# Attention scores in two sets of banks, roots as GpSimd powers, and a new order of the work around them

**Trace summary.** The page is one execution under the profiler, slowest core; times in us unless marked ns, Lnnn a source line. Parts: engine busy times, 40 slices in busy tenths (PEclk is TensorE's granted clock), DMA queues, the critical chain, the costliest instruction groups (busy, mean ns, idle before and its releaser), DMA issues.

```text
span 90.9 us, 2087 instructions
## 1 busy us (share of the span) xinstructions
PE 69.6 (77%) x616; PEld 51.5 (57%) x619; DVE 51.1 (56%) x173; ACT 47.7 (52%) x118; POOL 40.2 (44%) x71
## 2 busy tenths in 40 slices
PE   4996955999499987608996678999969699997000
PEld 1364433667376754103432557999959599996000
DVE  0016669758377269993160473776871878876100
ACT  0523555564688651738302598787881797632000
POOL 6004600001100003744057778678778777857720
PEclk9999999579999999975579999999999999999975
DMA  1999999920000000023201122110100000100000
GB/s 15 314 298 437 397 440 440 425 101 0 0 0 0 11 4 0 0 82 105 57 0 33 30 55 48 35 44 18 50 1 25 26 29 18 48 24 0 1 0 0
DMA packets 4664, 8.20 MB, mean 90 GB/s; under 512 B 906, under 2 KB 3732, under 8 KB 4400
## 3 DMA queue, kind: packets, MB, share of 16 engines
q1 hardware_dynamic: 3120, 6.53, 19.0%
q0 software_dynamic: 960, 1.07, 4.9%
q10 hardware_dynamic: 576, 0.50, 1.9%
HBM read 7.50 MB, written 1.52 MB: 99 GB/s over the span
## 4 chain that ended last, share of the span: by engine, by line
PE 41%; DVE 13%; ACT 11%; DMA 10%; issue 9%; POOL 6%; DVEq 3%; ACTq 2%; SPq 1%; POOLq 0%
PE ps L910 12%; PE ps L902 9%; DMA xs<-in_x 6%; PE ps L734 5%; PE ps L779 3%; DMA zl<-token_rows,idx 3%; PE ps L758 3%; DVE nm L491 3%; PE ps L795 3%; ACT pay L381 2%; DVE sh L494 2%; POOL out L287 2%; DVEq L719 2%; ACT t L407 2%; DVE st L457 2%
## 5 line engine op out<-in xcount | busy, mean ns | idle before, releaser
L279 POOL DMA_INDIRECT zl<-token_rows,idx x15 | 15.5, 1032 | 8.5 <-DVE idx L659 4.3
L734 PE MATMUL ps<-filler 128*128 128x512 bf16 x44 | 14.8, 494 | 4.7 <-POOL nmr L262 3.3
L287 POOL DMA_INDIRECT out<-fin,idx x15 | 15.1, 1007 | 5.5 <-issue 4.3
L910 PE MATMUL ps<-w2s,hts 128*128 x120 | 16.0, 277 | 1.1 <-issue 0.8
L902 PE MATMUL ps<-zts,w1c 128*128 128x128 f32 x120 | 16.1, 277 | 0.8 <-DVE zts L679 0.8
L910 PEld LDWEIGHTS ps<-w2s,hts 128*128 128x128 f32 x120 | 14.5, 192 | 1.6 <-issue 1.6
L902 PEld LDWEIGHTS ps<-zts,w1c 128*128 128x128 f32 x120 | 14.6, 191 | 1.3 <-DVE zts L679 1.0
L687 DVE TENSOR_TENSOR hs<-ps,pbs 128x512 f32<-128x512 f32 x15 | 10.2, 683 | 4.0 <-issue 2.1
L413 ACT ACTIVATE hts<-hs 128x512 f32<-128x512 f32 x15 | 9.3, 621 | 5.0 <-DVE hs L687 3.6
L734 PEld LDWEIGHTS ps<-filler 128*128 128x128 bf16 x46 | 5.0, 119 | 11.3 <-issue 4.4
L400 ACT COPY w1c<-w1s 128x512 f32 x15 | 9.2, 613 | 3.7 <-PE ps L902 3.6
(11 more groups left out here) (128 smaller groups left out, 96.8 us busy)
## 6 DMA issues: line engine op xcount, KB each, us to landing
w1s<-in_w SPq DMA_DIRECT2D x1, 2048.0 KB, 11.4
w2s<-in_w SPq DMA_DIRECT2D x1, 2048.0 KB, 15.8
xts<-in_xt SPq DMA_DIRECT2D x2, 256.0 KB, 5.0
xs<-in_x SPq DMA_DIRECT2D x2, 256.0 KB, 6.0
b2b<-in_b SPq DMA_DIRECT2D x1, 512.0 KB, 6.8
token_rows<-pay SPq DMA_DIRECT2D x1, 393.0 KB, 4.1
zl<-token_rows,idx POOLq DMA_INDIRECT x15, 2.5
out<-fin,idx POOLq DMA_INDIRECT x15, 2.2
```

What stands on the lines that cost most here:

```text
L279: nc.gpsimd.indirect_dma_start(out=zl[:, n % LANES, :], out_offset=None, in_=rows, in_offset=bass.IndirectOffsetOnAxis(ap=idx[:, n:n + 1], ...
L287: nc.gpsimd.indirect_dma_start(out=out_rows, out_offset=bass.IndirectOffsetOnAxis(ap=idx[:, n:n + 1], axis=0), in_=fin[:, n, :], in_offset ...
L734: mm(ps[:, bank, :], filler[:, 0:P], filler[:, :], start=True, stop=True)
L910: last = mm(ps[:, 4 + par, 0:D], hts[:, par, c * P:(c + 1) * P], w2s[:, bass.ds(e, 1), c * D:(c + 1) * D].rearrange("p a n -> p (a n)"), s ...
```

**Timings so far.**

| | us |
|---|---|
| time, median of 3 (92.06 to 93.05) | 92.2 |
| time of the profiled execution | 92.7 |
| its span | 90.9 |
| TensorE busy | 69.6 (77%) |
| VectorE busy | 51.1 (56%) |
| ScalarE busy | 47.7 (52%) |
| GpSimd busy | 40.2 (44%) |

**Computes.**

```python
def reference(x, ctx, Wq, Wk, Wv, Wo, bo, centroids, gamma, beta, W1, b1, W2, b2):
    # x (2, 512, 128), ctx (2, 32, 128), 16 heads of 8; W1 (8, 512, 128), W2 (8, 128, 512)
    x = x + attention(layernorm(x), ctx, Wq, Wk, Wv, Wo, bo)    # causal mask, 32 keys
    z = layernorm(x)
    expert = argmax(z @ centroids.T, axis=1)                    # one of 8 per row
    alpha = sigmoid(sum(z * centroids[expert]))
    h = (z - mean(z)) * rsqrt(var(z) + 1e-5) * gamma[e] + beta[e]
    y = z + relu(h @ W1[e].T + b1[e]) @ W2[e].T + b2[e]         # e: the expert of the row
    return x + alpha * y + (1 - alpha) * z
```

**Patch.** The scores of a tile become two products of 64 rows by 256 columns where they were four of 32 by 128, and even and odd tiles use different pairs of banks. The products that bring x into y are made ahead of the loop for tiles 0 to 2, in its first turn for 3 to 5, and after the last scores for 6 and 7. Each inverse root, which was a logarithm and an exponential on ScalarE and a Newton step of four instructions on GpSimd, becomes one GpSimd power with -0.5; the second layernorm's are taken for 3, 3 and 2 tiles where they were for 6 and 2. The copy of the turned weights of tile 6, and the second half of that of tile 7, move from ScalarE to VectorE. The order on ScalarE, VectorE, TensorE and GpSimd changes, and TensorE no longer waits for the roots (`s_nmr`) during the routing. The masks `vmask` and `heads` arrive with another input.

```diff
+ROOTS = ((0, 3), (3, 6), (6, 8))
+HH = H // 2
+KH = P // 2
...
-            def refine(out, u, rough, steps):
-                link(nc.gpsimd.tensor_tensor(steps[0], rough, rough, ALU.mult))
-                link(nc.gpsimd.tensor_tensor(steps[1], steps[0], u, ALU.mult))
-                link(nc.gpsimd.tensor_scalar(steps[2], steps[1], -0.5, 1.5, ALU.mult, ALU.add))
-                return nc.gpsimd.tensor_tensor(out, rough, steps[2], ALU.mult)
-            pool.wait_ge(s_pb, 16)
-            for b in range(B):
+            def to_minus_half(out, u):
+                power = half[:, 0:1]
+                if len(u.shape) == 3:
+                    power = power.unsqueeze(1)
+                return nc.gpsimd.tensor_tensor(out, u, power.to_broadcast(list(u.shape)), ALU.pow)
+            def scale_of(b):
+                t = slice(b * TB, (b + 1) * TB)
+                pool.wait_ge(s_ve, b + 1)
+                to_minus_half(rs[:, t], ve[:, t]).then_inc(s_rs, 1)
+            def add_bo(b):
+                pool.wait_ge(s_pb, 16)
                 pool.wait_ge(s_xt[b], 16)
                 nc.gpsimd.tensor_tensor(xtb[:, b * T:(b + 1) * T], xts[:, b * T:(b + 1) * T],
                                         pbs[:, PB["bo"]:PB["bo"] + 1].to_broadcast([P, T]), ALU.add).then_inc(s_xb, 1)
-                t = slice(b * TB, (b + 1) * TB)
-                pool.wait_ge(s_rough, b + 1)
-                refine(rs[:, t], ve[:, t], rough[:, t], [newton[:, k, t] for k in range(3)]).then_inc(s_rs, 1)
-            for k, (first, end) in enumerate(PARTS):
-                t = slice(first, end)
-                pool.wait_ge(s_u2, k + 1)
-                link(nc.gpsimd.tensor_scalar(less[:, t], mv2[:, t, 0], -1.0, None, ALU.mult))
-                pool.wait_ge(s_rough2, k + 1)
-                refine(r2[:, :, t], u2[:, :, t], rough2[:, :, t], [newton2[:, j, :, t] for j in range(3)]
-                       ).then_inc(s_r2, 1)
-                pool.wait_ge(s_r2, k + 1)
+            def roots(j):
+                t = slice(*ROOTS[j])
+                pool.wait_ge(s_u2, j + 1)
+                nc.gpsimd.tensor_scalar(less[:, t], mv2[:, t, 0], -1.0, None, ALU.mult)
+                link(to_minus_half(r2[:, :, t], u2[:, :, t]))
                 nc.gpsimd.tensor_tensor(nmr[:, t], less[:, t], r2[:, 1, t], ALU.mult).then_inc(s_nmr, 1)
+            def columns(k):
+                t = slice(*PARTS[k])
+                pool.wait_ge(s_oh, k + 1)
                 link(nc.gpsimd.tensor_tensor(sd2[:, t], u2[:, 1, t], r2[:, 1, t], ALU.mult))
+                nc.gpsimd.tensor_copy(pay[:, t, D + 1], mv2[:, t, 0])
                 link(nc.gpsimd.tensor_tensor(ratio[:, t], r2[:, 0, t], sd2[:, t], ALU.mult))
-                nc.gpsimd.tensor_copy(pay[:, t, D + 1], mv2[:, t, 0])
                 nc.gpsimd.tensor_tensor(pay[:, t, D + 2], r2[:, 0, t], mx[:, t], ALU.mult)
                 nc.gpsimd.tensor_tensor(pay[:, t, D], ratio[:, t], sd2[:, t], ALU.add).then_inc(s_paya, 1)
+            pool.wait_ge(s_half, 1)
+            scale_of(0)
+            add_bo(0)
+            add_bo(1)
+            scale_of(1)
+            roots(0)
+            roots(1)
+            columns(0)
+            roots(2)
+            columns(1)
...
             weigh(0)
+            copy_pt(0)
+            weigh(1)
             act.wait_ge(s_q, 3)
             nc.scalar.copy(qs[:, T:], ps[:, 6, :]).then_inc(s_qs, 1)
-            copy_pt(0)
-            weigh(1)
-            for n in range(NT - 2):
-                copy_pt(n + 1)
-                if n + 2 == TB:
-                    scale_of(1)
-                weigh(n + 2)
+            log_sums(0)
+            invert(0)
+            for n in range(1, 6):
+                copy_pt(n)
+                weigh(n + 1)
                 log_sums(n)
                 invert(n)
-            log_sums(6)
-            copy_pt(7)
-            invert(6)
-            def roots(k):
-                act.wait_ge(s_u2, k + 1)
-                t = slice(*PARTS[k])
-                nc.scalar.activation(lu2[:, :, t], u2[:, :, t], ACT.Ln).then_inc(s_lu2, 1)
-                act.wait_ge(s_lu2, k + 1)
-                nc.scalar.activation(rough2[:, :, t], lu2[:, :, t], ACT.Exp, scale=-0.5).then_inc(s_rough2, 1)
-            def make_z(k, tiles):
-                act.wait_ge(s_nmr, k + 1)
-                for n in tiles:
+            weigh(7)
+            copy_pt(7, slice(0, 2 * P))
+            for n in (6, 7):
+                log_sums(n)
+                invert(n)
+            def make_z(j):
+                act.wait_ge(s_nmr, j + 1)
+                for n in range(*ROOTS[j]):
                     last = nc.scalar.activation(pay[:, n, 0:D], y_of(n)[:, 0:D], ACT.Identity,
                                                 scale=r2[:, 1, n:n + 1], bias=nmr[:, n:n + 1])
-                last.then_inc(s_za, 1)
-            log_sums(7)
-            invert(7)
-            roots(0)
-            make_z(0, range(NT - 2))
-            roots(1)
-            make_z(1, range(NT - 2, NT))
+                return last
+            act.wait_ge(s_u2, 2)
+            make_z(0)
+            make_z(1).then_inc(s_za, 1)
+            make_z(2).then_inc(s_za, 1)
...
             def shift(n):
+                first = 2 * (n % 2)
+                score = ps[:, first:first + 2, 0:HH * KV].rearrange("p c (h k) -> p c h k", k=KV)
                 dve.wait_ge(s_s, n + 1)
-                nmn = nm[:, n, :].rearrange("p (c h) -> p c h", c=C)
+                nmn = nm[:, n, :].rearrange("p (c h) -> p c h", c=2)
                 link(nc.vector.tensor_reduce(nmn, score, X, ALU.max, negate=True))
                 if n >= 3:
                     dve.wait_ge(s_exp, n - 2)
-                nc.vector.tensor_tensor(sh[:, n % 3, :, :].rearrange("p (c h) k -> p c h k", c=C), score,
-                                        nmn.unsqueeze(3).to_broadcast([P, C, HC, KV]), ALU.add).then_inc(s_sub, 1)
+                nc.vector.tensor_tensor(sh[:, n % 3, :, :].rearrange("p (c h) k -> p c h k", c=2), score,
+                                        nmn.unsqueeze(3).to_broadcast([P, 2, HH, KV]), ALU.add).then_inc(s_sub, 1)
+            def copy_pt(n, cols=slice(0, C * P)):
+                dve.wait_ge(s_t, n + 1)
+                dve.wait_ge(s_o, n - 1)
+                nc.vector.tensor_copy(pt[:, n % 2, cols], turned(n, cols)).then_inc(s_pt, 1)
...
             variances(0)
             shift(0)
+            shift(1)
             spread_v()
-            shift(1)
+            shift(2)
+            apply(0)
             stats(1)
-            shift(2)
+            shift(3)
             variances(1)
-            for n in range(3, NT):
+            apply(1)
+            stats2(0)
+            for n in range(4, 7):
                 shift(n)
-                apply(n - 3)
-                if n >= 4:
-                    stats2(n - 4)
+                apply(n - 2)
+                stats2(n - 3)
+            shift(7)
+            copy_pt(6)
             apply(5)
             stats2(4)
+            copy_pt(7, slice(2 * P, C * P))
+            dve.wait_ge(s_st2, 3)
+            link_all(*[moments(n) for n in range(3)])
+            variances2(0)
             apply(6)
             dve.wait_ge(s_y, 6)
-            link_all(top_score(0), nc.vector.bn_stats(st2[:, 5, :], y_of(5)[:, 0:D]))
-            link_all(is_top(0), *[moments(n) for n in range(3)])
+            link_all(nc.vector.bn_stats(st2[:, 5, :], y_of(5)[:, 0:D]), top_score(0))
+            link_all(*[moments(n) for n in range(3, 6)], is_top(0))
+            variances2(1)
             apply(7)
-            link_all(top_code(0), *[moments(n) for n in range(3, 6)])
+            link_all(top_code(0))
             link_all(first_top(0))
             onehot(0)
-            variances2(0)
             dve.wait_ge(s_y, 7)
             link_all(nc.vector.bn_stats(st2[:, 6, :], y_of(6)[:, 0:D]))
             moments(6)
             dve.wait_ge(s_y, NT)
-            link_all(top_score(1), nc.vector.bn_stats(st2[:, 7, :], y_of(7)[:, 0:D]))
-            link_all(is_top(1), moments(7))
+            link_all(nc.vector.bn_stats(st2[:, 7, :], y_of(7)[:, 0:D]), top_score(1))
+            link_all(moments(7), is_top(1))
+            variances2(2)
             link_all(top_code(1))
...
                 if n == 1:
                     pe.wait_ge(s_qs, 2)
-                if n >= 1:
-                    pe.wait_ge(s_sub, n)
-                for c in range(C):
-                    r = slice(c * KV, (c + 1) * KV)
-                    last = mm(ps[:, c, 0:P], qs[r, n * P:(n + 1) * P], kblk[r, b, :, :].rearrange("p h k -> p (h k)"),
-                              start=True, stop=k > 0)
+                if n >= 2:
+                    pe.wait_ge(s_sub, n - 1)
+                for g in range(2):
+                    r = slice(g * KH, (g + 1) * KH)
+                    last = mm(ps[:, 2 * (n % 2) + g, 0:HH * KV], qs[r, n * P:(n + 1) * P],
```

(125 more changed lines are left out.)

7 lines of the change are left out of this document (removed).

**Outcome.** Run time went down by 6.7%.

| | before | after |
|---|---|---|
| time, median of 4, us | 92.37 (92.06 to 93.05) | 86.54 (85.69 to 87.05) |
| ratio | | 0.933, 95% interval 0.923 to 0.943 |
| profiled execution, its time | 92.7 | 87.05 |
| its span | 90.9 | 85.3 |
| first maxima start | 8.89 | 8.47 |

The change is 6.7% faster. The span loses 5.6 us: -0.2 up to the second exponential, 1.9 from there to the last product onto y (20.99 to 19.11), 3.6 from there to the first gather (11.94 to 8.31), and 0.3 in the loop over the slots (44.41 to 44.16).

A forecast was written before the change was run, and what follows sets the result against it. The prediction took ScalarE's own work per tile to bound the attention loop, and the write and index paths to the gather to bound the routing: 92.2 - 3.3 - 3.7 = 85.2 us, range 83.0 to 88.5.

The forecast's parts named there:

- The routing's term: From the last product onto y to the first gather: 4.0 us estimated gain, taken as 3.7.
- two roads to the gather: Routing: after the change the write puts the gather near 42.3 us, and the index path ends near 42.5.
- The write's road: Routing: last two z tiles done by 38 us, then the write's 4.1 us puts the gather near 42.3.
- The loop over tiles: Attention loop: at most 4.0 us of VectorE's and ScalarE's idle time mostly goes; 3.3 us counted as gain.
- ScalarE's own work as the new limit: Attention loop: as the dependences go, ScalarE's own work per tile becomes the limit; 3.3 us counted for the loop.
- The two sets of banks: Attention loop: with the rerouted roots, take away most of VectorE's 2.6 us for scores and ScalarE's 1.4 for roots.
- The rival, a slow power: GpSimd powers at 4 us each delay the first softmax 3 us and queue into the write: 95 us; slower, chance 0.05.
- The filler: Routing: filler may run on into the gather's arrival, so 3.7 us taken where 4.0 was estimated.

**Why the prediction was right, and which terms were not.**

**The main cause, shown.** The kernel went from 92.37 to 86.54 us chiefly because inverse roots no longer hold up what waits for them, in two places. In the routing the last rows' z tiles stood on ScalarE behind six other z tiles and two rounds of logarithm and exponential, and the write of those rows and the indices, which waited for the same roots through TensorE's filler, together released the gather that starts the expert loop. With the second layernorm's old roots put back into the changed kernel, in two groups, the gather came 1.58 us later; with the powers kept but taken for 6 and 2 tiles instead of 3, 3 and 2, it came 1.83 us later and the time was 88.36 us. So the split in three is what carries this part, and not the power by itself: without the split the power for six tiles takes 2.28 us and holds back all six. Whether the old roots in three groups would have done as well was not tried. In the attention loop, putting back only the second batch's old roots cost 1.38 us. These two make 3.0 of the 5.6 us of span; of the rest, 2.0 us lie in the routing and were not tried alone (below). The times of the two kernels with old roots, 89.84 and 89.14 us, went up by more than 1.58 and 1.38 us, since their slots also took 1.9 and 1.3 us longer, mostly for another reason, told at the end.

**The direction and the size.** The forecast was 85.2 us in a range of 83.0 to 88.5; 86.54 is inside. The routing's term came out, by errors that cancelled; the loop's was twice too large.

**The routing: 3.7 us forecast, 3.6 found, by a partly wrong road.** The forecast held that two roads to the gather had to open, the index products, which stood behind filler, and the last write. That reading stands: in the kernel before the write landed at about 45.3 us and the indices were ready at 45.51, and with its filler freed alone it took 91.85 us beside 91.78, because the write still held the gather. In the changed kernel the indices are ready at 39.93, 1.2 us before the gather, and the write decides. The filler's price had a part that the forecast didn't name: TensorE stood idle 3.27 us for the roots, its granted clock was 0.50 from 40 to 46 us, and eight filler products took 3.59 us where twelve take 2.75 us at 1.00.

The write's road was forecast as 3.95 us from the start of the last product onto y to the last z tiles done, 4.1 to landing and 0.2 to the gather. Measured were 5.27 us, 0.4 more to the last `pay` value, 2.1 to landing and 1.0 to the gather. The 4.1 was the row of the 393 KB write; the one that is waited for has 131 KB. The z tiles were late because of GpSimd: the last power starts at 35.29 although its variances were there at 34.1, behind the columns of the first six tiles. The landing was priced 2.0 us too high and the rest 2.5 us too low; that the two nearly cancel is luck.

Where the 3.6 us were won, in us:

| | kernel before | changed, old roots put back in 2 groups | changed |
|---|---|---|---|
| last product onto y to last `pay` value | 7.66 | 6.68 | 5.14 |
| from there to the gather | 4.28 | 3.21 | 3.17 |

From the second column to the third is what the roots give as tried. The 1.0 us between the first two in the upper row was not tried alone; the changed order on VectorE, which all experiments on the changed kernel kept, is the likely cause, since it gives the first six variances before the last product onto y ends (32.08 against 32.83) where they came after it (34.97 against 34.55). The lower row is mostly the landing of the small write, 3.1 to 2.1 us; why it lands faster stays open.

**The loop over tiles: 3.3 us forecast, 1.7 found.** This is the term that was mis-sized. The forecast added up the idle time that VectorE had for scores and ScalarE for the roots, 4.0 us, and took most of it as gain. That idle time did go, all but 0.7 us, and the loop's gain was half of it. Over half of VectorE's part, 1.48 of 2.6 us, stood ahead of the second exponential, a stretch that got no shorter; and the one long pause, for the second batch's roots, is worth the 1.38 us that putting it back cost. Two things were left out:
- The turn, from one tile's mix to the next, became longer: 2.2 to 2.5 us, mostly 2.34, where the middle turns of the kernel before, but for the one with the pause, took 1.9 to 2.1. The changed order puts the product onto y of a tile at the end of its own turn, so that mix, logarithm, exponential, weighing, statistics, product and the next mix form one ring. With the product put one mix later the turn took 2.19 us and this stretch 0.55 us less. The forecast named ScalarE's own work as the new limit; that is 1.9 us a tile, and it was not the limit in either order.
- The start gave back what the second set of banks brought. The first exponential's inputs were ready at 9.9 us, but a small copy stands before it in ScalarE's queue and waits until 11.63 for a product that TensorE now makes later; the exponential starts at 11.71 where it started at 10.67. This was read from the two timelines and not tried.

```profile
11.63 0.17 ACT L335 COPY pbs<-ps 128x8 f32<-128x8 f32 x1 [1.48 <-PE ps L851]
11.71 0.72 ACT L342 ACTIVATE pr<-sh,rs 128x512 f32<-128x512 f32 x1
```

**The two sets of banks** were forecast to remove VectorE's waits turn by turn. With one set the kernel took 87.74 us, 1.2 us more, and nearly all of it (1.1) lay before the second exponential; from there to the last product onto y took 19.16 us where it took 19.11. In the new order the scores of later tiles are issued when the shift before is done anyway.

**The price of the scores.** In the chains of waits the 64-row products take 0.63 us of TensorE per tile (four instructions) where the 32-row ones took 0.43 (eight). That ate most of what the residual's products gave back by leaving the loop: there the two products onto y took 0.66 us a tile together (0.43 and 0.23), and the one that is left takes 0.43 to 0.50. The Trainium skill, page TensorEngine Tiling (Array Packing), section Gotcha 1: PSUM Pressure, says that different row tiles cannot access the same PSUM bank at the same time. By that rule four 32-row products need four banks, and two sets of them would fill all eight of the kernel's `ps`; 64-row products are what lets a tile's scores live in two. No run here shows the rule; the trace shows the price of the wider products, 0.2 us a tile.

**The rival, a slow power.** The forecast's way to a slower kernel was a GpSimd power of 4 us. Measured were 1.0 to 1.4 us for 4 to 6 numbers a row and 2.28 for 12. The Trainium skill, page Perfetto Trace Analysis, section GPSIMD Engine Instruction, says to time GpSimd's instructions by the spacing of their starts and not by the reported duration. Here the two agree: from the start of the 12-number power at 31.75 to the next GpSimd instruction at 34.12 there are 2.37 us.

**The filler.** The forecast took 0.3 us off the gain for filler that might run into the gather's arrival. It ended 2.3 us before the first slot's product instead, TensorE stood idle and its granted clock fell to 0.50 from 46 to 48 us. With six more filler products the clock was 1.00, the slots took 43.95 us in place of 44.16, and the time was 86.48 us: worth nothing that can be told from the spread of the runs. The likely reason is that the gathers, one in 1.3 us, pace the first slots.

**What to carry to other kernels.**

Ask of every small serial step (a root, a scale) what stands behind it on the same in-order engine, and split it so that the part that is needed last doesn't wait for the rest; here three groups in place of two were worth 1.8 us of routing. Idle time summed over a loop is not gain: draw the ring of latencies that the new order closes, since moving one product to the end of its turn cost 0.15 us a turn. Price a transfer by its own row, with its own size. When two paths end at one wait within 0.2 us of each other, freeing one alone wins nothing, and says nothing against the need to free it: look at when each of them is ready.

**What was not expected of the hardware.**

- The power on GpSimd has a fixed part: it took 1.04 to 1.17 us for 4 numbers a row, 1.34 for 6 and 2.28 for 12. From these, an estimate is 0.4 us and 0.16 us for each number a row. So three small groups take longer in sum than two (1.34 + 1.36 + 1.17 against 2.28 + 1.19 us), and won because the first could start early.
- In all three kernels that had the four Newton steps of an old root put back on GpSimd, it paused 2.2 to 2.9 us before its first scatter, where the changed kernel paused 0.30, though the semaphore that the scatter waits for had been there for about 3 us. With the clock at 1.00 the slots of two of them took 45.3 and 45.4 us where they took 43.95 to 44.40 without Newton steps. About 1.1 to 1.3 us of what those runs cost is this and not the roots' wait. The kernel before, with still more GpSimd instructions, paused only 0.48 us there, so the number of instructions alone is not the reason. It stays open.
- A half-speed TensorE at the start of the slots cost nothing that shows where the gathers paced it. In the kernel with the old roots, where the clock was 0.50 until 50 us, filler that kept it at 1.00 made the slots 0.8 us shorter, 0.5 of it in the first slot's result.
